# A graph network's edge-feature product, moved from layer 0 to the sort pass

**Trace summary.** How to read it: one execution, slowest core, us unless ns; L and a number is a source line. 1 busy time by engine, 2 the same in 40 slices (tenths; PEclk the granted TensorE clock), 3 DMA queues, 4 the chain that set the end, 5 groups by cost and what they waited for, 6 DMA issues and landing times. The chain is left out here.

```text
span 8670.7 us, 194488 instructions
## 1 busy us (share of the span) xinstructions
PE 4983.3 (57%) x44832; PEld 4148.8 (48%) x44833; DVE 5234.4 (60%) x18608; ACT 3812.9 (44%) x11245; POOL 6235.7 (72%) x6844
## 2 busy tenths in 40 slices
PE   0222222222388888888874544445554488878887
PEld 0111111111277777777763444444444466657776
DVE  6666666666677777777766222222222377778888
ACT  3000000000277777777762222222222355558887
POOL 0777777777377777777762777777777766669998
PEclk9999999999999999999996555555555588889999
DMA  4222222222153333333350222222222233338887
GB/s 154 56 57 56 57 56 57 56 57 56 43 172 81 81 81 81 81 81 81 81 76 20 79 80 79 79 80 79 80 79 79 81 72 71 73 70 209 207 207 196
DMA packets 904036, 762.90 MB, mean 88 GB/s; under 512 B 352948, under 2 KB 810867, under 8 KB 903988
## 3 DMA queue, kind: packets, MB, share of 16 engines
q1 hardware_dynamic: 692698, 392.17, 18.2%
q0 software_dynamic: 188224, 341.43, 13.5%
q10 hardware_dynamic: 23066, 28.74, 1.0%
HBM read 479.93 MB, written 281.95 MB: 88 GB/s over the span
## 5 line engine op out<-in xcount | busy, mean ns | idle before, releaser
L1357 POOL DMA_INDIRECT rows_by_target<-send_msg,send_want x1708 | 1640.2, 960 | 666.3 <-issue 519.1
L1022 POOL DMA_INDIRECT layer_bt<-table_b,layer_row x1708 | 1619.1, 948 | 649.8 <-issue 514.0
L592 POOL DMA_INDIRECT rows_by_source<-sort_edge,sort_row_i x1612 | 1563.6, 970 | 686.9 <-issue 479.1
L1421 PE MATMUL send_ps_x<-lut_x,send_hot_t 128*128 x5124 | 896.5, 364 | 1065.0 <-ACT send_msg L1382 1051.6
L1421 PEld LDWEIGHTS send_ps_x<-lut_x,send_hot_t 128*128 128x128 bf16 x5124 | 685.9, 139 | 1230.1 <-issue 1176.7
L1401 DVE COPY send_msg<-send_ps_x 128x384 f32<-128x384 f32 x427 | 238.0, 557 | 1598.9 <-DMA rows_by_target<-send_msg,send_want 1598.9
L553 PE MATMUL sort_pre<-sort_hot,earlier_b 128*128 128x392 bf16 x403 | 204.2, 507 | 1536.2 <-DVE sort_hot L491 1536.2
L1203 PE MATMUL layer_ps_ag<-lut,layer_hot_t 128*128 x5124 | 871.1, 277 | 312.4 <-DVE layer_prod L1113 305.6
L573 ACT ACTIVATE sort_edge<-sort_lo 128x12 f32 (+1 forms) x403 | 87.5, 217 | 1919.0 <-DMA sort_edge<-edge_attr 1873.5
L1786 POOL TENSOR_SCALAR target_hot<-iota,target_dest,target_weight 128x128 f32<-128x128 f32 x902 | 784.1, 877 | 104.1 <-DVE target_weight L1874 97.2
L553 PEld LDWEIGHTS sort_pre<-sort_hot,earlier_b 128*128 128x128 bf16 x403 | 41.9, 104 | 1621.3 <-DVE sort_hot L491 830.8
(11 more groups left out here) (237 smaller groups left out, 13401.0 us busy)
## 6 DMA issues: line engine op xcount, KB each, us to landing
target_msg<-rows_by_target SPq DMA_DIRECT2D x451, 256.0 KB, 3.8
weights_row<-rows_by_target SPq DMA_DIRECT2D x451, 136.0 KB, 2.6
layer_row<-rows_by_source SPq DMA_DIRECT2D x427, 140.0 KB
target_line<-sources_by_target SPq DMA_DIRECT2D x451, 128.0 KB, 3.4
sort_edge<-edge_attr SPq DMA_DIRECT2D x402, 140.0 KB, 2.4
layer_bt<-table_b,layer_row POOLq DMA_INDIRECT x1708
rows_by_target<-send_msg,send_want POOLq DMA_INDIRECT x1708, 2.4
rows_by_source<-sort_edge,sort_row_i POOLq DMA_INDIRECT x1612, 2.3
```

What stands on the lines that cost most here:

```text
L592: nc.gpsimd.indirect_dma_start(c.rows_s[:, :], bass.IndirectOffsetOnAxis(row_i[:, q, 0, j:j + 1], 0), edge[:, q, j, :], None).then_inc(edg ...
L1022: nc.gpsimd.indirect_dma_start(bt[:, q, j, :], None, c.tab_b[0:pl.n, :], bass.IndirectOffsetOnAxis(row_i[:, q, j, DST:DST + 1], 0)).then_i ...
L1357: nc.gpsimd.indirect_dma_start(c.rows_d[:, :], bass.IndirectOffsetOnAxis(want[:, q, j:j + 1], 0), msg[:, q, j, :], None).then_inc(sent[q], 16)
L1421: last = t_.matmul(ps_x[t][:, j, 0:W], hot_t[:, t, j * P:(j + 1) * P], c.lut_x[:, bass.ds(blocks[j // UNIT[0]] * (3 * W) + k * W, W)], sta ...
```

**Old kernel.**

| | us |
|---|---|
| profiled execution, its own time | 8672.47 |
| its span | 8670.7 |
| GpSimd busy / VectorE / TensorE / ScalarE | 6235.7 / 5234.4 / 4983.3 / 3812.9 |
| longest wait of GpSimd before a scatter of the sort pass (the first) | 196.0 |
| longest wait of GpSimd before a gather of layer 0 (the first) | 115.7 |
| sort pass, one group by TensorE: first prefix matmul, three, and four totals | 0.51 + 0.70 + 0.53 |
| layer 0, one group: four transposes of attributes | 0.60 |
| layer 0, one group: ScalarE reads 128x512 from PSUM (exp) | 0.69 |

**Computes.**

```python
h = relu(layernorm(x))
ni, nj = h[src], h[dst]
mask = edge_attr[:, 0:1] < 8
fcat = concat([ni, nj, ni - nj, edge_attr[:, :65]], axis=1)
f = elu(fcat @ Wf + bf) * mask            # edge_attr[:, :65] @ Wf[384:449] is the edge-feature product
a = tanh(((ni @ Wq) * (f @ Wk) * 128 ** -0.5) @ Wa)
s = exp(a) / exp(segment_sum(a, src))[src]
x = x + (h + segment_sum(s * f, src)) @ Wu + bu
# the second layer: an MLP weight for every edge, degrees, and a weighted segment sum by dst
```

**Modification.** The product of 65 attributes with the weights is formed in the sort pass: TensorE transposes the attributes of the next group, ScalarE copies them out, TensorE multiplies, and ScalarE copies the product from PSUM into the row. A row is now 134 numbers (536 B): 128 of the product, the first attribute, five fields. The edge load has its own slots (`raw`), and no longer waits for a scatter. In layer 0 the transposes and the copy are gone, and the fourth matmul has the identity as its stationary matrix and the row as its moving one.

```diff
-SRC_1, SRC_HI, DST_LO, DST, DROW = 65, 66, 67, 68, 69
+FIRST_ATTR, SRC_1, SRC_HI, DST_LO, DST, DROW = 128, 129, 130, 131, 132, 133
+SW = 134
...
-    c.rows_s = nc.dram_tensor("rows_by_source", [pl.dump[0] + G * P, attr], f32).ap()
+    c.rows_s = nc.dram_tensor("rows_by_source", [pl.dump[0] + G * P, SW], f32).ap()
...
-                    wait(sp, edge_done[q], at.uses(SLOTS, 0, -1) * (16 * G))
+                    wait(sp, attr_turned, at.g(1 - SLOTS))
+                    wait(sp, first_ready, at.g(1 - SLOTS))
...
+                def turn_attr(at, ahead):
+                    q = at.slot(SLOTS, ahead)
+                    last_one = at.groups is not None and at.u + ahead == LAST
+                    pe.wait_ge(raw_in[q], at.uses(SLOTS, ahead) * 16 + (16 if last_one else 0))
+
+                    wait(pe, attr_t_ready, at.g(ahead))
+                    for j in range(G):
+                        last = t.transpose(ps_attr[0:c.ef, j * P:(j + 1) * P], raw[:, q, j, 0:c.ef], c.ident[:, :])
+                    last.then_inc(attr_turned, 1)
+
+                def product(at):
+                    pe.wait_ge(attr_t_ready, at.g(1))
+
+                    wait(pe, y_out, at.g(1 - 2))
+                    for j in range(G):
+                        last = t.matmul(ps_y[at.slot(2)][:, j, :], attr_t[:, at.slot(2), j * P:(j + 1) * P], c.w4[:, :],
+                                        start=True, stop=True)
+                    last.then_inc(y_ready, 1)
...
-                run_groups(pe, groups, 0, body)
+                def body(at):
+                    if at.has(0):
+                        prefix(at)
+                    if at.has(1):
+                        turn_attr(at, 1)
+                    if at.has(0):
+                        product(at)
+
+                pe.wait_ge(c.weights_in, 16 * c.weight_loads)
+                run_groups(pe, groups, 1, body)
...
+                def evacuate_attr(at, ahead):
+                    act.wait_ge(attr_turned, at.g(ahead + 1))
+
+                    wait(act, y_ready, at.g(ahead + 1 - 2))
+                    nc.scalar.activation(attr_t[:, at.slot(2, ahead), :], ps_attr[0:c.ef, :], ACT.Copy).then_inc(attr_t_ready, 1)
+
+                def fields(at):
                     q = at.slot(SLOTS)
 
-                    act.wait_ge(edge_in[q], at.uses(SLOTS) * 16 + (16 if at.last else 0))
+                    wait(act, edge_done[q], at.uses(SLOTS, 0, -1) * (16 * G))
+                    nc.scalar.activation(edge[:, q, :, FIRST_ATTR], raw[:, q, :, 0], ACT.Copy).then_inc(first_ready, 1)
                     nc.scalar.activation(edge[:, q, :, SRC_1:DST],
                                          lo[:, :, at.tiles()].rearrange("p f g -> p g f"), ACT.Copy)
                     nc.scalar.activation(edge_i[:, q, :, DST], ends[:, 1, at.tiles()], ACT.Copy)
+                    act.wait_ge(y_ready, at.g(1))
+                    nc.scalar.activation(edge[:, q, :, 0:P], ps_y[at.slot(2)], ACT.Copy).then_inc(y_out, 1)
                     act.wait_ge(row_ready, at.g(1))
...
-        row = s.sb("row", [P, 4, G, attr])
+        row = s.sb("row", [P, 4, G, SW])
...
-                        last = t_.matmul(ps_ag[t][:, j, 0:d], attr_t[:, t, j * P:(j + 1) * P], c.w4[:, :],
-                                         start=False, stop=True)
+                        last = t_.matmul(ps_ag[t][:, j, 0:d], c.ident[:, :], row[:, q, j, 0:d], start=False, stop=True)
...
-                    if at.has(5):
-                        turn_attr(at, 5)
```

More of the change, by code:

```diff
@@ L21 @@
 EPS = 1e-5
-SRC_1, SRC_HI, DST_LO, DST, DROW = 65, 66, 67, 68, 69
-META = 5
+FIRST_ATTR, SRC_1, SRC_HI, DST_LO, DST, DROW = 128, 129, 130, 131, 132, 133
+SW = 134
 T_META = 4
@@ L62, in gnn @@
     nb, hid, ef = pl.nb, pl.hid, pl.ef
-    assert d == P and ef == SRC_1 and attr == ef + META
+    assert d == P == FIRST_ATTR
     c = Shared()
@@ L141, in gnn @@
         c.fill_d = sb("fill_d", [P, G, TW])
-        with nc.sbuf_tensor("fill_s", [P, G, attr], f32) as c.fill_s:
+        with nc.sbuf_tensor("fill_s", [P, G, SW], f32) as c.fill_s:
             setup_phase(nc, c)
@@ L316, in sort_phase @@
         row_i = s.sb("row_i", [P, SLOTS, 2, G], i32)
-        edge = s.sb("edge", [P, SLOTS, G, attr])
+        raw = s.sb("raw", [P, SLOTS, G, attr])
+        attr_t = s.sb("attr_t", [c.ef, 2, G * P])
+        edge = s.sb("edge", [P, SLOTS, G, SW])
         edge_i = edge[:, :, :, :].bitcast(i32)
@@ L320, in sort_phase @@
         add = [s.bank(f"add{u}")[:, 0:2 * nb].rearrange("p (k n) -> p k n", k=2) for u in range(U)]
+        ps_attr = s.bank("ps_attr")
+        ps_y = [s.bank(f"ps_y{u}")[:, :].rearrange("p (g n) -> p g n", g=G) for u in range(2)]
         edge_done = [s.sem(f"edge_done{q}") for q in range(SLOTS)]
-        edge_in = [s.sem(f"edge_in{q}") for q in range(SLOTS)]
+        raw_in = [s.sem(f"raw_in{q}") for q in range(SLOTS)]
         (s_ends, s_tails, s_pad, s_key, s_cnt, s_sign, s_tot, s_base, s_bot, s_blkw, s_blkr) = s.sems(
@@ L349, in _ @@
                 v.memset(ends[:, :, :], nb * P).then_inc(s_pad, 1)
-                v.memset(edge[:, :, :, :], 0.0).then_inc(s_pad, 1)
+                v.memset(raw[:, :, :, :], 0.0).then_inc(s_pad, 1)
                 v.memset(c.accd[:, c.LAST, :], 0.0).then_inc(s_pad, 1)
@@ L449, in sort_phase @@
         (row_cast, rank_a, rank_b, run_ready, hot_ready, prefix_ready, row_bits_b, row_bits_c, row_bits_e, row_ready,
-         fields_ready, filled_s, x_in, pool_step) = s.sems(
+         fields_ready, filled_s, x_in, pool_step, attr_turned, attr_t_ready, first_ready, y_ready, y_out) = s.sems(
             "row_cast rank_a rank_b run_ready hot_ready prefix_ready row_bits_b row_bits_c row_bits_e row_ready "
-            "fields_ready filled_s x_in pool_step")
+            "fields_ready filled_s x_in pool_step attr_turned attr_t_ready first_ready y_ready y_out")
         groups = C // G
@@ L466, in body @@
                     q = at.slot(SLOTS)
-                    wait(sp, edge_done[q], at.uses(SLOTS, 0, -1) * (16 * G))
+                    wait(sp, attr_turned, at.g(1 - SLOTS))
+                    wait(sp, first_ready, at.g(1 - SLOTS))
                     if at.last:
-                        sp.dma_start(edge[:, q, 0:pl.peeled, :].rearrange("p g n -> p (g n)"),
-                                     attr_v[:, LAST * G * attr:]).then_inc(edge_in[q], 16)
-                        sp.dma_start(edge[0:pl.rest, q, pl.peeled, :], c.edge_attr[whole:, :]).then_inc(edge_in[q], 16)
-                    else:
-                        sp.dma_start(edge[:, q, :, :].rearrange("p g n -> p (g n)"),
-                                     attr_v[:, bass.ds(at.g() * (G * attr), G * attr)]).then_inc(edge_in[q], 16)
+                        sp.dma_start(raw[:, q, 0:pl.peeled, :].rearrange("p g n -> p (g n)"),
+                                     attr_v[:, LAST * G * attr:]).then_inc(raw_in[q], 16)
+                        sp.dma_start(raw[0:pl.rest, q, pl.peeled, :], c.edge_attr[whole:, :]).then_inc(raw_in[q], 16)
+                    else:
+                        sp.dma_start(raw[:, q, :, :].rearrange("p g n -> p (g n)"),
+                                     attr_v[:, bass.ds(at.g() * (G * attr), G * attr)]).then_inc(raw_in[q], 16)
                 run_groups(sp, groups, 0, body, peel=1)
@@ L546, in _, with prefix @@
                 t = nc.tensor
-                def body(at):
+                def turn_attr(at, ahead):
[13 more added lines that the diff above has]
+                    last.then_inc(y_ready, 1)
+                def prefix(at):
                     u = at.slot(U)
@@ L575, in body @@
                     nc.scalar.activation(edge_i[:, q, :, DST], ends[:, 1, at.tiles()], ACT.Copy)
+                    act.wait_ge(y_ready, at.g(1))
+                    nc.scalar.activation(edge[:, q, :, 0:P], ps_y[at.slot(2)], ACT.Copy).then_inc(y_out, 1)
                     act.wait_ge(row_ready, at.g(1))
                     nc.scalar.activation(edge_i[:, q, :, DROW], row_i[:, q, 1, :], ACT.Copy).then_inc(fields_ready, 1)
-                run_groups(act, groups, 0, body, peel=1)
+                def body(at):
+                    if at.has(0):
+                        fields(at)
+                    if at.has(1):
+                        evacuate_attr(at, 1)
+                run_groups(act, groups, 1, body, peel=1)
                 act.wait_ge(c.weights_in, 16 * c.weight_loads)
@@ L964, in layer0_edges @@
         hot_t = s.sb("hot_t", [P, 2, G * P], bf16)
-        attr_t = s.sb("attr_t", [ef, 2, G * P])
         bt = s.sb("bt", [P, 4, G, d])
@@ L974, in layer0_edges @@
         ps_hot = s.bank("ps_hot")
-        ps_attr = s.bank("ps_attr")
         ps_sum = [s.bank(f"ps_sum{u}") for u in range(2)]
@@ L978, in layer0_edges @@
         b_in = [s.sem(f"b_in{q}") for q in range(4)]
-        (fields_ready, source_ready, hot_ready, turned, attr_turned, hot_t_ready, attr_t_ready, ag_ready,
```

(14 more changed lines are left out.)

**After the run.** New time over old: 1.0071, so slower.

The changed kernel takes 8728.77 us, median of 4 runs (8727.32 to 8729.83), against 8667.07 us before (4 runs, 8664.09 to 8671.41): a ratio of 1.0071, 95% interval 1.0053 to 1.0088. It is slower by about 60 us (61.7 by the medians, 54.8 between the two profiled executions, of which that of before was one of the longer ones).

What follows compares the result with a forecast made beforehand. GpSimd's indirect DMAs were taken to bound the kernel, with the added work in idle time. 8666 us plus 8 for the start and first longer row loads gave 8674 us, range 8655 to 8710.

Steps and rivals of the forecast that it cites:

- the sort pass, whose cost was put at nothing: Sort pass: the added transposes, product and copies fit into idle time, so no time was added to the forecast for them.
- GpSimd sets the pace in the sort pass and in layer 0: GpSimd's indirect DMAs set the pace: 5.0 us per group of four gathers in layer 0, 5.1 in the sort pass.
- Nothing is gained in layer 0: Layer 0: removing four transposes and one 0.58 us copy leaves GpSimd's chain of gathers as long as before.
- A wider row is not felt by GpSimd, as the send pass scatters 784 B at 960 ns: Sort pass scatter: rows growing from 280 to 536 B should not lengthen it from 970 ns.
- The added work fits into idle time: TensorE 2.2 of 3.8 us, ScalarE 1.5 of 4.7: Sort pass, per group: TensorE's transposes (0.60) and product (1.55), and ScalarE's copies, fit into waits for old scatters to land.
- The start costs 3 to 10 us: Ahead of the first scatter: padding and tail fills of the rows double, 3 MB each, adding 3 to 10 us.
- The wait for the first row loads of layer 0: Start of layer 0: the first longer row loads add 1 or 2 us.
- The strongest slower case: a ring of engines at 5.3 us a group, 8734 us: Sort pass: three engines' hand-overs take 5.3 us a group, not 5.15; 403 groups cost 60 us; slower overall given 0.17.

**Why the prediction missed.**

The prediction was 8674 us, between 8655 and 8710, and the kernel took 8729. The step that failed is the sort pass, whose cost was put at nothing: it grew by 43.1 us, of 61.7 in all. The main cause: GpSimd, which sets the pace there, takes 0.96 us for a scatter as a rule, but scatters that begin under a VectorE instruction with two inputs in SBUF (most of all the multiply of the ranks with the one-hot matrix) stand still until it ends and take over 1.02 us, and the change made them more frequent and longer: 213 of 1612 in place of 99. What this adds went from 19.3 to 62.7 us, and with these VectorE instructions reading one input from PSUM the changed kernel had one such scatter and took 8665.4 us, against 8664.9 of the kernel before on the same chip.

The Trainium skill, page "SBUF — State Buffer", section "Who interferes with whom", says that a VectorE instruction with two SBUF inputs contends with a GpSimd instruction that reads SBUF, and that the one which starts first holds the port while the other waits. For the scatter the traces agree: 204 of the 213 long ones began under the multiply. Where the scatter came first they agree only in part: with one more VectorE instruction put ahead of the multiply in the kernel before, 78 multiplies began within 0.03 us of a scatter's start and took 0.59 us in place of 0.56, and the scatters 0.96; but 300 multiplies of the kernel before that began 0.1 to 0.9 us into a scatter took 0.56 as ever, so the scatter does not hold them up through all of its 0.96 us.

**GpSimd sets the pace in the sort pass and in layer 0.** Right. After the change GpSimd waited 3.4 us for other engines in 2000 us of the sort pass.

**Nothing is gained in layer 0.** Right: 2152.7 us from the first gather to the end of the last, 2153.2 before, though four transposes and a copy of 0.58 us a group are gone.

**A wider row is not felt by GpSimd, as the send pass scatters 784 B at 960 ns.** This failed, for the smaller part of the 43 us. The width itself costs the scatter nothing, as said: 957 ns with 536 B once nothing stood in its way. But the 970 ns of before were taken for a constant of the instruction. They were a mean of 0.96 us and, for one in sixteen, of 1.15, and the difference between a sort scatter at 970 and a send scatter at 960, with the wider row the cheaper one, was the hint. Which scatters are long depends on when VectorE runs, and this the change moved in two ways. The first is the width: a 536 B row lands 0.09 us later, and VectorE waits for the landing (wide rows alone, without the product: 9 us more in the pass). The second is the added work.

**The added work fits into idle time: TensorE 2.2 of 3.8 us, ScalarE 1.5 of 4.7.** It fits by busy time, but that this makes it free is the step that failed for the larger part: with the product in bf16, rows as wide, 34 of the 43 us were gone. The cost of the transposes and the product was read in layer 0, at a granted clock of 0.99, and in the sort pass the clock was 0.56: they took 1.0 and 1.8 us a group on average, 2.8 in place of 2.2. TensorE is not full, busy 3.7 us of a group of 5.2, but it takes its work in order: the transposes wait 1.5 us a group for ScalarE, the product follows them, and the prefix sums, which VectorE needs, come behind both. VectorE waited 61.8 us for them. Idle time of VectorE did absorb that wait; what was not asked is what VectorE's lateness does to its neighbour. In the kernel before, an extra VectorE instruction that put the multiply 0.27 us later in each group made the pass 28.6 us longer.

**The start costs 3 to 10 us.** The range held, at 9.5 us, partly by luck. The cause that was named, the wider fills, gave 5.6: ScalarE had issued its loads of x that much later (201.4 against 195.8), and with wide rows alone the first scatter came 5.6 us later too. The other 3.9 are the first group's transposes, product and copies, which the sum did not have. The wait for the first row loads of layer 0, put at 1 or 2 us, grew by 1.8.

**The strongest slower case: a ring of engines at 5.3 us a group, 8734 us.** The case was that the engines pass each group round too slowly. The time was near by luck, as the mechanism was another. (It also counted from 5.15 us a group, where the pass before took 5.10.) The ring bound nothing: ScalarE and VectorE went on waiting for landed scatters, all the lost time of the pass is busy time of GpSimd, and with the ring in place but the scatters undisturbed the pass took 5.05 us a group.

**What to carry to other kernels.**

Before an engine's mean is taken as the price of an instruction, look at the spread: two lengths of the same instruction, the longer one always at the same place in the loop, point to another engine, as here. Where GpSimd issues indirect DMAs at the pace of the kernel, look at which VectorE instructions read two inputs from SBUF at the same time, and let one of the inputs come from PSUM, or move them. Idle time of an engine is not a licence to run it later: a shift of 0.1 to 0.3 us was enough here.

**What was not expected of the hardware.**

- An indirect DMA of GpSimd can be held up by VectorE without any semaphore between them: the scatter takes the rest of the VectorE instruction less about 0.13 us longer (0.39 us to go, 0.27 more). A multiply with one input in PSUM and 0.40 us to go cost it nothing, and none of 352 scatters was long that began with over 0.2 us of the multiply to go when all the VectorE instructions in question read one input from PSUM.
- It goes the other way too. With the scatters undisturbed in this way, one of VectorE's integer instructions for the row numbers took 331 ns on average, in the kernel before 159: 327 of 380 began 0.5 to 0.7 us into a scatter and ended 0.93 us into it. VectorE still waited 541 us for landed scatters after that, so this delay was taken up by idle time. The same section of the Trainium skill says that VectorE's tensor_scalar can take the shared port and then contends with GpSimd; these 331 ns agree.
- TensorE's granted clock in the sort pass fell when TensorE was given more work: 1.00 where it was busy 493.5 us in 1900, 0.56 where it was busy 1359.8 us, and 0.50 with the product in bf16 and 986.9 us. It does not follow from the work alone: of five executions of the kernel with the bf16 product, four had 0.73 over the whole span and one 0.848, as the kernel before.
